# Four layers as one pipeline, with the weights of the last two layers loaded in eight pieces

**Trace summary.** The page is one execution under the profiler, slowest core; times in us unless marked ns, Lnnn a source line. Parts: engine busy times, 40 slices in busy tenths (PEclk is TensorE's granted clock), DMA queues, the critical chain, the costliest instruction groups (busy, mean ns, idle before and its releaser), DMA issues.

```text
span 4037.2 us, 76839 instructions
## 1 busy us (share of the span) xinstructions
PE 3445.5 (85%) x28932; PEld 2537.3 (63%) x28932; DVE 2738.7 (68%) x5417; ACT 1942.1 (48%) x3203; POOL 1393.7 (35%) x1677
## 2 busy tenths in 40 slices
PE   3888888888867999999599999999999996999998
PEld 2555555555545767776467777777777775777776
DVE  5777777777745666666476666666667655777775
ACT  1455555454543555555244444444444443666665
POOL 8888888788722212111101001010010002222221
PEclk8999999999988999999799999999999998999999
DMA  2111111111112222222211111111111102222221
GB/s 81 41 41 41 41 43 44 45 44 44 37 55 68 67 69 67 66 70 59 69 38 33 42 30 37 37 33 42 30 37 37 30 16 60 74 74 74 73 74 48
DMA packets 367968, 202.98 MB, mean 50 GB/s; under 512 B 26736, under 2 KB 366832, under 8 KB 367216
## 3 DMA queue, kind: packets, MB, share of 16 engines
q1 hardware_dynamic: 345072, 181.29, 16.2%
q10 hardware_dynamic: 22528, 16.79, 1.4%
HBM read 28.10 MB, written 16.78 MB: 11 GB/s over the span
## 4 chain that ended last, share of the span: by engine, by line
PE 56%; DVE 21%; ACT 10%; issue 8%; DMA 1%; SPq 1%; ACTq 0%; DVEq 0%; POOL 0%
PE ring L468 40%; PE pOZ L468 7%; DVE nm L1031 6%; PE pY L468 6%; ACT prob L781 3%; DVE rt L938 3%; PE ring L568 2%; DVE xb L1082 2%; ACT g L841 2%; ACT wsel L841 1%; DVE rt L934 1%; ACT sg L830 1%; DVE acc L1082 1%; DVE qk L943 1%; ACT L781 1%
## 5 line engine op out<-in xcount | busy, mean ns | idle before, releaser
L1031 DVE TENSOR_REDUCE nm<-ring 128x4 f32<-128x1024 f32 (+1 forms) x896 | 1087.9, 1219 | 334.4 <-PE ring L468 319.3
L781 ACT ACTIVATE prob<-ring 128x1024 f32<-128x1024 f32 x896 | 908.5, 1032 | 652.2 <-PE ring L468 642.8
L468 PE MATMUL ring<-KS,QS 126*128 126x256 bf16 x4096 | 612.8, 266 | 53.1 <-DVE nm L1031 21.0
L468 PE MATMUL ring<-QS,KS 128*128 128x256 bf16 (+1 forms) x4096 | 591.2, 260 | 69.7 <-DVE acc L1082 29.8
L468 PE MATMUL ring<-xnT,w_even 128*128 128x256 f32 x2176 | 529.2, 391 | 38.8 <-DVE nm L1031 19.3
L468 PE MATMUL ring<-constb_sb 128*128 128x256 bf16 x2048 | 481.8, 276 | 41.5 <-ACT prob L781 14.8
L468 PEld LDWEIGHTS ring<-KS,QS 126*128 126x128 bf16 x4096 | 368.7, 101 | 199.7 <-issue 51.3
L468 PEld LDWEIGHTS ring<-QS,KS 128*128 128x128 bf16 x4096 | 355.2, 98 | 217.1 <-issue 73.7
L468 PE MATMUL pOZ<-prob,V 128*32 128x256 f32 (+1 forms) x8192 | 481.1, 358 | 3.7 <-ACT prob L781 3.5
L468 PEld LDWEIGHTS ring<-xnT,w_even 128*128 128x128 f32 x2176 | 408.0, 196 | 110.2 <-DVE nm L1031 28.0
L1281 POOL TENSOR_TENSOR parts<-res,parts 128x512 bf16<-128x512 f32 x128 | 148.7, 1162 | 673.1 <-ACT parts L765 673.1
(11 more groups left out here) (178 smaller groups left out, 5259.9 us busy)
## 6 DMA issues: line engine op xcount, KB each, us to landing
QS<-parts SPq DMA_DIRECT2D x1152, 64.0 KB
KS<-parts SPq DMA_DIRECT2D x1152, 64.0 KB
xres<-xo SPq DMA_DIRECT2D x96, 128.0 KB, 1.9
x<-xres ACTq DMA_DIRECT2D x96, 128.0 KB, 2.0
x<-x_dram ACTq DMA_DIRECT2D x32, 128.0 KB, 2.1
QS<-nmT SPq DMA_DIRECT2D x256, 8.0 KB, 1.8
out_dram<-xo SPq DMA_DIRECT2D x32, 128.0 KB, 2.0
w_even<-w_dram SPq DMA_DIRECT2D x1, 4038.0 KB, 12.8
```

The costliest lines, as they stand in the source:

```text
L468: return pe.matmul(out, lhsT, rhs, start=start, stop=stop, skip_group_check=loose)
L781: act.activation(B.prob[:, k % PROBS, :], tile[:, :], ACT.Exp, scale=SCALE).then_inc(done, 1)
L1031: dve.tensor_reduce(B.nm[:, b, h0:h0 + heads], tile[:, :].rearrange("p (h k) -> p h k", k=keys), AX.X, ALU.max, negate=True).then_inc(done, 1)
```

**Starting point.**

| | us |
|---|---|
| median of three runs | 4039.67 |
| lowest, highest | 4039.38, 4041.96 |
| profiled execution | 4039.34 |
| its span | 4037.2 |
| TensorE (PE) busy | 3445.5 (85%) |
| VectorE (DVE) busy | 2738.7 (68%) |
| ScalarE (ACT) busy | 1942.1 (48%) |
| GpSimd (POOL) busy | 1393.7 (35%) |

**Task.**

```python
x = L0_attn_x                      # (32, 256, 128)
# per layer, cut to what matters:
#   q, k, v = projections of layernorm(x); a = softmax(q k^T / sqrt(8)) v   (causal in layers 2 and 4)
#   x = x + a @ Wo + feed_forward(...)
# feed_forward: layer 1 attention over heads per token and 8 soft-gated experts; layer 2 gate/up/down, 384 hidden,
#   integer weights; layer 3 eight routed experts (top 2) and a shared one; layer 4 one expert chosen per batch
```

**Change tried.** All engines now walk one sequence of steps over all layers. Step n of a layer has the place g = 32 l + n, so the last five steps of a layer (28 to 32) share their places with the first five of the next (-4 to 0). In a shared place each engine executes all words of the old layer's step, then all words of the new layer's step. There is one ring order, and one set of ring semaphores, for the whole kernel; the three slots of `x`, `xnT`, `QS` and `KS` go on rotating across the boundary (32 l + m modulo 3). Where a wait counts an earlier batch and there is none in this layer, it now waits for the matching batch of the layer before (`passed`). A load of batch m waits for the store of that batch. The weights of layers 1 and 2 are loaded at the very start, ahead of the constants; those of layers 3 and 4 come in eight pieces, one at each of the steps 2 to 9 of the layer before them. Two aliases of layer 1 (`x1b`, `x1`) move from `rt` to `shared`.

```diff
+SYNC_ORDER = [
+    "stack place store",
+    "stack place store weights",
+    "stack place store weights",
+    "stack place store",
+]
...
-def in_order(order, actions):
-
-    def step(n, j):
-        for word in order.split():
-            ahead, action = actions[word]
-            if works(n, ahead):
-                action(n + ahead, (j + ahead) % 2, (j + ahead) % 3)
-    return step
-
-
-def steps(step):
-
-    for n in range(-4, NB + 1):
-        step(n, n % UNROLL)
...
+def words(orders):
+
+    for g in range(-4, NB * len(orders) + 1):
+        for l, order in enumerate(orders):
+            n = g - NB * l
+            if -4 <= n <= NB:
+                for word in (["begin"] if n == -4 else []) + order.split():
+                    yield l, n, word
+
+
+def along(orders, layers):
+
+    for l, n, word in words(orders[:len(layers)]):
+        layers[l](n, word)
...
+            m = n + ahead
+            action(m, m % 2, (NB * l + m) % 3)
...
+def passed(engine, L, m, signal):
+
+    K, i = (L, m) if m >= 0 else (L.before, m + NB)
+    if K is not None:
+        sem, count = signal(K, i)
+        engine.wait_ge(sem, count)
...
-        B.x1b, B.x1, B.rT = B.rt[:, 0:2, :], B.rt[:, 2, :], B.sg[:, 0, 0:S]
+        B.x1b, B.x1, B.rT = B.shared[:, 1, 0:2, :], B.shared[:, 0, 2, :], B.sg[:, 0, 0:S]
...
+        ring_at = Ring(ORDER[:layers])
+        tile_full = [sem(f"tile_full{i}") for i in range(RING)]
+        tile_read = [sem(f"tile_read{i}") for i in range(RING)]
...
+        load_weights(0)
+        if len(layer_state) > 1:
+            load_weights(1)
         sp.dma_start(const[:, :], dram.const).then_inc(consts_loaded, DMA)
         sp.dma_start(B.staged, dram.constb).then_inc(consts_loaded, DMA)
-        for L in layer_state:
+        def layer(L):
             l, last = L.l, L.l == len(layer_state) - 1
 
-            if l == 0:
-                load_weights(0)
-            if l + 1 < len(layer_state):
-                load_weights(l + 1)
...
+            def next_weights(m, p, t):
+
+                piece = m - FIRST_CHUNK
+                if l + 2 < len(layer_state) and 0 <= piece < CHUNKS:
+                    if piece == 0:
+                        sp.wait_ge(L.x_stored, NB * DMA)
+                    cuts = [WEIGHTS[l + 2][1] * i // CHUNKS for i in range(CHUNKS + 1)]
+                    a, b = cuts[piece], cuts[piece + 1]
+                    sp.dma_start(w_sb[l % 2][:, a:b], dram.w[l + 2][:, a:b]).then_inc(w_loaded[l + 2], DMA)
...
+        for l, n, word in words(SYNC_ORDER[:len(layers)]):
+            run, _ = layers[l]
+            if word != "weights":
+                run(n, word)
+            elif l > 0:
+                layers[l - 1][1](n, 0, 0)
...
-        for L in layer_state:
+        def layer(L):
             l = L.l
-            if l > 0:
-                act.wait_ge(layer_state[l - 1].x_stored, NB * DMA)
 
             def load(m, p, s):
 
-                xb_count, loaded_count = worked_out(act, m - 2, DMA * m)
-                need(act, L.xb_ready, xb_count)
-                need(act, L.x_loaded, loaded_count)
+                passed(act, L, m - 3, lambda K, i: (K.xb_ready, i + 1))
+                if l > 0:
+                    act.wait_ge(L.before.x_stored, DMA * (m + 1))
+                need(act, L.x_loaded, DMA * m)
```

More of the change, by code:

```diff
@@ L48 @@
 PROBS = 4
+FIRST_CHUNK, CHUNKS = 2, 8
 BANK = 512
@@ L129, in need @@
 def need(engine, sem, count):
[L131 to L138, removed]
-def works(n, batches_ahead):
-    return not isinstance(n, int) or 0 <= n + batches_ahead < NB
-def in_order(order, actions):
-    def step(n, j):
-        for word in order.split():
-            ahead, action = actions[word]
-            if works(n, ahead):
-                action(n + ahead, (j + ahead) % 2, (j + ahead) % 3)
-    return step
@@ L156, in steps @@
-def steps(step):
-    for n in range(-4, NB + 1):
-        step(n, n % UNROLL)
-class Ring:
[L165 to L190, removed]
+    if count > 0:
+        engine.wait_ge(sem, count)
@@ new lines, in works, with by_word, run @@
+def works(n, batches_ahead):
+    return 0 <= n + batches_ahead < NB
+def words(orders):
[8 more added lines that the diff above has]
+        layers[l](n, word)
+def by_word(l, begin, actions):
+    def run(n, word):
+        if word == "begin":
+            begin()
+            return
+        ahead, action = actions[word]
+        if works(n, ahead):
+            m = n + ahead
+            action(m, m % 2, (NB * l + m) % 3)
+    return run
@@ new lines, in passed, with __init__, at @@
+def passed(engine, L, m, signal):
+    K, i = (L, m) if m >= 0 else (L.before, m + NB)
+    if K is not None:
+        sem, count = signal(K, i)
+        engine.wait_ge(sem, count)
+class Ring:
+    def __init__(self, orders):
+        self.places, held, at = {}, [0] * RING, 0
+        for l, n, word in words(orders):
+            if len(word) > 1 and word != "begin" and word[0] != "V" and works(n, AHEAD[word[0]]):
+                slot = at % RING
+                self.places[l, n + AHEAD[word[0]], word[0], int(word[1:])] = (slot, held[slot])
+                held[slot] += 1
+                at += 1
+    def at(self, L, m, name, k):
+        return self.places[L.l, m, name, k]
@@ L290, in build @@
             L.l = l
+            L.before = layer_state[l - 1] if l > 0 else None
             L.causal = CAUSAL[l]
@@ L293, in build @@
             L.TE = TE
-            L.tile_full = [sem(f"{q}tile_full{i}") for i in range(RING)]
-            L.tile_read = [sem(f"{q}tile_read{i}") for i in range(RING)]
             L.x_loaded = sem(q + "x_loaded")
@@ L336, in build @@
                 L.r_ready = sem(q + "r_ready")
-            L.ring = Ring(ORDER[l])
             fields = WEIGHTS[l][0]
@@ L343, in full @@
         def full(engine, L, m, name, k):
-            slot, before = L.ring.at(m, name, k)
-            engine.wait_ge(L.tile_full[slot], before + 1)
-            return ring[slot], L.tile_read[slot]
+            slot, before = ring_at.at(L, m, name, k)
+            engine.wait_ge(tile_full[slot], before + 1)
+            return ring[slot], tile_read[slot]
         def read(engine, L, m, name, k):
-            slot, before = L.ring.at(m, name, k)
-            engine.wait_ge(L.tile_read[slot], before + 1)
+            slot, before = ring_at.at(L, m, name, k)
+            engine.wait_ge(tile_read[slot], before + 1)
         dram = Names()
@@ L357, in build @@
         sync_program(nc, block, B, layer_state, read, dram, const, w_sb, xres, consts_loaded, w_loaded)
-        tensor_program(nc, block, B, layer_state, ring, pOZ, pY, c, ident, identb, cb, consts_loaded, cleared, constb_ready, w_loaded, read)
+        tensor_program(nc, block, B, layer_state, ring, ring_at, tile_full, tile_read, pOZ, pY, c, ident, identb, cb, consts_loaded, cleared, constb_ready, w_loaded, read)
         scalar_program(nc, block, B, layer_state, full, read, dram, xres, pOZ)
@@ L398, in stack @@
                     sp.dma_start(B.KS[t][slot_rows(other, part), :, :], B.parts[:, p, 1, part, :]).then_inc(L.stacked[p], DMA)
[L400 to L427, removed]
@@ L429, in _, with stack, place @@
-            steps(step)
-            sp.wait_ge(L.x_stored, NB * DMA)
+            def stack(m, p, t):
+                passed(sp, L, m - 3, lambda K, i: (K.pv_done, K.TE * (i + 1)))
+                sp.wait_ge(L.hi_ready, m + 1)
+                stack_part(p, t, 0)
+                sp.wait_ge(L.mid_ready, m + 1)
+                stack_part(p, t, 1)
+                sp.wait_ge(L.parts_ready, m + 1)
+                stack_part(p, t, 2)
+            def place(m, p, t):
+                read(sp, L, m, "T", 0)
+                for part in range(2):
+                    sp.dma_start(B.QS[t][ROW_MAX + part:ROW_MAX + part + 1, :, :], B.nmT[:, p, part, :])\
+                        .then_inc(L.max_placed, DMA)
@@ new lines, in store @@
+            def store(m, p, t):
+                sp.wait_ge(L.residual_done, m + 1)
+                need(sp, L.x_stored, DMA * m)
+                if last:
+                    dst = dram.out[bass.ts(m, S), :].rearrange("(b p) d -> p b d", p=P)
+                    sp.dma_start(dst, B.xo[:, p, :].rearrange("p (b d) -> p b d", d=D)).then_inc(L.x_stored, DMA)
+                else:
+                    dst = xres[bass.ds(m, 1), :, :].rearrange("a p t -> (a p) t")
+                    sp.dma_start(dst, B.xo[:, p, :]).then_inc(L.x_stored, DMA)
@@ L434, in m_tiles @@
+            return by_word(l, lambda: None, {"stack": (2, stack), "place": (1, place), "store": (-1, store)}), next_weights
+        layers = [layer(L) for L in layer_state]
+        for l, n, word in words(SYNC_ORDER[:len(layers)]):
[4 more added lines that the diff above has]
+                layers[l - 1][1](n, 0, 0)
+        sp.wait_ge(layer_state[-1].x_stored, NB * DMA)
 def m_tiles(causal):
@@ L448, in e_tiles, with tensor_program @@
```

(110 more changed lines are left out.)

13 lines of the change are left out of this document (5 added, 8 removed).

**Outcome.** The edit saved 2.7% of the run time.

The kernel takes 3931.59 us after the change (median of four runs, 3929.4 to 3932.57), against 4040.3 us before (four runs, 4039.38 to 4041.96). The ratio is 0.973, with a 95% interval of 0.9713 to 0.9747: 109 us faster.

The account below looks back on a forecast made before the run. TensorE was taken to bound the kernel inside layers, but not around the three boundaries. 4040 us less a 135 us ceiling there plus 45 us coming back gave 3950 us, range 3920 to 3985.

Parts of the forecast that it names:

- The sum: At the three layer boundaries: the whole forecast gain, 90 us, from 135 us saved less 45 us coming back.
- The failed step: Across the whole kernel: arithmetic, the fill at the start and the drain at the end stay; no gain inside layers.
- The shared steps: At each boundary: the new layer's fill can run during the old layer's last steps; no separate size given.
- The barrier and the weight transfer: At layer boundaries: the first load waits for the old layer's last store, then stands behind the weight transfer for 13 us.
- The sum at the boundaries: Over the three boundary stretches of 96, 72 and 72 us: 135 us saved at most, less 45 us back.
- ceiling: At the three boundaries: 240 us of stretches less 105 us of TensorE work at inner rates, 135 us at most.
- The mechanism named: About three steps per boundary: TensorE waits for projections and row maxima to pass VectorE and ScalarE; 15 us per boundary.
- the inner rates of the forecast: TensorE inside layers: 0.81 busy at clock 0.93 in the first, then 0.92 and 0.91 at 1.00.
- the other term: At the three boundaries: time that comes back through TensorE's waits, 15 us each, 45 us in all.
- The rival: Five shared steps per boundary: in-order queues block each other 9.5 us a step, 142 us, about 4047 us; slower 0.02.

**Why the prediction was right in its range, and where it missed.**

The forecast was 3950 us, in a range of 3920 to 3985; measured were 3931.6, against 4040.3 before. The direction and the cause at the boundaries were right: the stretches where one layer ends and the next begins shrank from 504.7 to 423.1 us, as the next layer now fills while the old one drains. The sum, 90 us, was all put on these stretches. They give 81.6 us, and another 28 us came from a place the forecast held to be untouched. That the number came so near is partly luck, as two errors of opposite sign meet in it. With the new kernel's ring of PSUM tiles (the three buffers that TensorE fills) put back to its old order, and so with hardly more than what was forecast, it took 3970.7 us: 70 us gained where 90 were forecast. The ring, which was not in the sum, gave 39 us on top.

**The failed step: "The arithmetic stays, as do the fill at the start and the drain at the end", with no term for the inside of the layers.** The diff also rewrote how a tile of the PSUM ring gets its slot. Before, each step began at slot 0; after, the slots go on. In layers whose steps fill 29, 20 and 32 tiles the old rule began each step with the slot of the last tile but one, where the slot of an older tile was to be had. Putting only the restart back took the changed kernel from 3931.6 to 3970.7 us; taking only the restart out of the old kernel took it from 4040.9 to 4001.1 us. This is 39 to 40 us, the largest single part of the gain together with the shared steps. In layers 2 and 3 it comes as less waiting (the time outside matmuls fell from 48.2 to 37.1 us and from 104.0 to 90.6 us). In layer 1 that time stayed (189.3 and 190.0 us), and the same matmuls took 776.2 in place of 791.6 us at a mean granted clock of 0.94 in place of 0.93. Layer 4, with 21 tiles, a multiple of three, did not change: 20.2 us a step in all kernels. Counting the words of the order strings ahead of the prediction would have shown the remainders.

**The shared steps** were forecast to hide the fill of a layer behind the last steps of the one before. With the layers run in turn and everything else kept the kernel took 3971.6 us, 40.0 more. TensorE then waits again 10.7 us for the stacks (the copies of queries and keys that the scores need) and 7.9 us for the transposed batch at the first boundary; with shared steps it waits 1.8 us for the transposed batch and not at all for the stacks.

**The barrier and the weight transfer**, which the forecast read from one load of 12.96 us, are worth the rest: 29.5 us with the layers in turn and the ring running (4001.1 against 3971.6). Most of it they cost only together. The barrier alone was 9.6 us (3981.2 us); the transfer alone, at the same place with loads that wait for their own batch only, was nothing (3970.9 us); in eight pieces or in one it made no difference either (3931.6 and 3929.2 us). Both together cost 10.7 and 10.3 us more than the barrier alone at the two boundaries with a transfer, and nothing more at the third, which has none. The mechanism of these 21 us is the meeting: loads and transfer were released by the same store, and the 128 KB load that took 1.92 us with no transfer beside it took 12.96 us with one, and 10.83 us at the second boundary. The forecast gave this wait as the reason for all three boundaries; the third has no transfer. The Trainium skill says in "DMA: Bandwidth & Descriptors", section "Issuing engines are not separate DMA queues", that transfers started by different engines end up on the same 16 DMA engines and interleave. By that rule, issuing the load from ScalarE and the weights from the sync engine gives no protection; the trace agrees, with 12.96 against 1.92 us.

**The sum at the boundaries** was a ceiling of 135 us less 45 us given back. Measured are 81.6 us, so some 53 us did not come. The mechanism named, projections and row maxima that pass VectorE and ScalarE at the end of shared steps, is in the trace, but small: over the three boundaries TensorE waits 27.1 us for row maxima, where it waited 20.8 us before, and 7.5 us for the rotation of projections, where it waited for none. That is 14 of the 45 us; another 7 us are new waits for attention outputs. The ceiling was too high as well. It took TensorE's work as its busy time multiplied by the mean clock of the whole stretch, idle time at the low clock included. For the same matmuls of the three stretches this product is 308 us before and 323 us after, so it makes the old work too small. With 323 us at the inner rates of the forecast (0.81 busy at a clock of 0.93, then 0.92 and 0.91) the stretches would take 374 us in place of 504.7. By this estimate the ceiling was 130 us, and 49 us of it did not come, so the ceiling was some 5 us too high and the other term some 4 us too small; where the other 28 of the 49 us are lost was not tested. The clock's part is in the ceiling too: in the three boundary stretches the same matmuls took 347.8 in place of 362.6 us, at a mean granted clock of 0.92, 0.91 and 0.96 in place of 0.79, 0.86 and 0.89. The Trainium skill, "TensorE: Matmul & The Clock Gate", section "What's actually happening", has TensorE at 1.2 GHz when it was idle and at 2.4 GHz when busy. The trace agrees: in the 12 us of the old kernel in which TensorE did no matmul (1954 to 1966 us) the granted clock is 0.50, the lower level.

**The rival**, in-order queues blocking each other for 9.5 us in each shared step, did not come about: all the time outside matmuls that is left in the three boundary stretches is 75.2 us, of 142.0 before, and this rival alone was priced at 142 us. Inside the layers the largest cost seen is one step of layer 1 that took 37.9 us where the layers in turn have 34.2.

In short: of the 109 us some 40 are the ring that no longer restarts, 40 the shared steps and 29 the end of the barrier and of its meeting with the transfer. The parts, taken in this order, 39.8 + 29.5 + 40.0 (4040.9 to 4001.1 to 3971.6 to 3931.6), make up the whole, and the ring's part is the same (39.1) taken out last. Between the second and the third kernel of this row more edits lie (one ring order for all layers, the moved aliases, the order of the first transfers). They weren't tried one by one, but there is little room for them: the start of the kernel, where the last acts, differs by 0.5 us, the inside of layer 4 by 1.7 us, and the third boundary not at all once the barrier is put back.

**What to carry to other kernels.**

When buffers rotate, count the uses per step of the loop: a rotation that restarts each step loses a buffer at the seam unless the count divides evenly. A diff that joins stages often rewrites such bookkeeping, so cost the inner loop too, even where its order of work is unchanged. At a seam between stages, look for a large transfer that is released by the same signal as a small urgent one. Moving either out of the way may be enough.

**What the runs showed of the hardware that was not expected.**

One load of 128 KB took 12.96 us while a transfer of 4038 KB was under way from another engine's queue, and 1.92 us without. With the loads issued ahead of it the same transfer cost the kernel nothing. Amid the boundary, where it took 12.2 us, the loads had gone out before it and the stacks came as it ended. Inside a layer, where it took 13.2 us, nine stack transfers were issued beside it, and TensorE waited for none of them.

The same matmuls can take less time though TensorE idles as long: inside layer 1, with only the order of the ring's slots changed, 776.2 in place of 791.6 us, at 0.94 of the clock in place of 0.93, with 190.0 and 189.3 us outside matmuls.

Cutting a transfer into eight pieces changed the time by less than the runs scatter (3931.59 and 3929.22 us, with ranges of 3929.4 to 3932.57 and 3928.84 to 3934.34).
